# A decoder layer with a recurrent mixer, cross-attention and a ternary feed-forward part: first steps rearranged, feed-forward weights made ternary after the mixer's loop and turned by DMA, V copied from a template, attention placed ahead of the mixer's last work

## What was changed

In the first steps, ScalarE squares all of x before the first mixer step, and takes the magnitudes of the feed-forward weights while it would wait for the scan in steps 1 to 3; the scales of x come in three groups (4, 4 and 8 sequences); VectorE takes the attention's largest weights before XT of step 1, and forms the tables from them after step 2. The ternary forms of the three feed-forward weights move from mixer steps 3 and 4 to the mixer's last steps, and are written in blocks. Six DMA transposes, two a step in attention steps 5 to 7 of the DMA queue's order, replace 48 transposes on TensorE and six copies on VectorE and ScalarE. GpSimd fills one template at the start, and four DMA copies of 512 KB put it into the V buffers. Five attention steps instead of four stand between the mixer's last steps, three of them cut open or placed inside a mixer step, and the last output of the mixer is turned in a PSUM bank of its own.

```diff
+    ps_ot_last = psum16[:, 4, 512:512 + GP * P].rearrange("p (g c t) -> p g c t", g=G, c=DC)
...
     def group(n):
-        return slice(4 * n, 4 * n + 4)
+        return slice(4 * n, 4 * n + 4) if n < 2 else slice(8, 16)
     def x_squares(act, n):
         act.wait_ge(x_in[n], 16)
...
         act.wait_ge(xsq_done, n + 1)
     def x_rms(pool, n):
-        pool.wait_ge(xsq_done, n + 1)
-        nc.gpsimd.tensor_tensor(xvar[:, group(n)], xsq[:, group(n)], K.eps[:, 0:4], ALU.add).then_inc(xvar_done, 1)
+        pool.wait_ge(xsq_done, n + 1 if n < 2 else 4)
+        nc.gpsimd.tensor_tensor(xvar[:, group(n)], xsq[:, group(n)], K.eps[:, group(n)], ALU.add).then_inc(xvar_done, 1)
         pool.wait_ge(xvar_done, n + 1)
-        nc.gpsimd.tensor_tensor(xr[:, group(n)], xvar[:, group(n)], K.mhalf[:, 0:4], ALU.pow).then_inc(xr_done, 1)
+        nc.gpsimd.tensor_tensor(xr[:, group(n)], xvar[:, group(n)], K.mhalf[:, group(n)], ALU.pow).then_inc(xr_done, 1)
...
-    def factors(dve):
+    def weight_maxima(dve):
         dve.wait_ge(attn_in, 4 * 16)
         dve.tensor_reduce(big[:, 0:1], WqS[:], AX.XY, ALU.max, apply_absolute_value=True).then_inc(big_done, 1)
         dve.tensor_reduce(big[:, 1:2], WkvS[:, 0:D], AX.X, ALU.max, apply_absolute_value=True).then_inc(big_done, 1)
         dve.tensor_reduce(big[:, 2:3], ctx_all[:], AX.XY, ALU.max, apply_absolute_value=True).then_inc(big_done, 1)
+    def factors(dve):
...
-    def fill_values(pool, i):
-        nc.gpsimd.memset(V[i], 0.0).then_inc(V_filled, 1)
-        pool.wait_ge(V_filled, 2 * i + 1)
-        nc.gpsimd.memset(V[i].rearrange("p (g e) r -> p g (e r)", e=2)[:, :, HD:2 * R:R + R // 2], 1.0).then_inc(V_filled, 1)
-    return dict(sync=sync, gpsimd=gpsimd, scalar=scalar, vector=vector, tensor=tensor, fill_values=fill_values,
-                steps=Pipeline(B, 8, NB, 2), NCH=NCH, V_filled=V_filled, X2_done=X2_done, rq_done=rq_done, MT_done=MT_done, max_done=max_done,
+    def fill_values(pool):
+        nc.gpsimd.memset(VF[:], 0.0).then_inc(V_filled, 1)
+        pool.wait_ge(V_filled, 1)
+        nc.gpsimd.memset(VF[:].rearrange("p (g e) r -> p g (e r)", e=2)[:, :, HD:2 * R:R + R // 2], 1.0).then_inc(V_filled, 1)
+    def copy_values(sp, i):
+        sp.wait_ge(V_filled, 2)
+        sp.dma_start(V[i], VF[:]).then_inc(V_in[i], 16)
...
     def ternary(dve, n):
         wait(dve, ter_done, n)
         dve.tensor_scalar(low, raw[:, n], nthr[:, n:n + 1], None, ALU.is_lt).then_inc(low_done, 1)
         dve.wait_ge(low_done, n + 1)
-        dve.scalar_tensor_tensor(out=ter[:, n], in0=raw[:, n], scalar=thr[:, n:n + 1], in1=low,
-                                 op0=ALU.is_gt, op1=ALU.subtract).then_inc(ter_done, 1)
-    def transposes(pe, n):
-        pe.wait_ge(ter_done, n_w)
-        wait(pe, WT_done, n)
-        wait(pe, WT2_done, n)
+        blocks = "p (k b d) -> p b k d"
         for b in range(2):
-            for k in range(IC):
-                if n < 2:
-                    at, source = k * P, k * D + b * P
-                else:
-                    c, o = k // DC, k % DC
-                    at, source = c * D + o * P, o * I + (4 * b + c) * P
-                ins = pe.transpose(ps_t[b][:, at:at + P], ter[:, n, source:source + P], ident16[:])
-            ins.then_inc(T_done, 1)
-    def first_bank(dve, n):
-        dve.wait_ge(T_done, 2 * n + 1)
-        dve.tensor_copy(FW[:, 2 * n], ps_t[0]).then_inc(WT_done, 1)
-    def second_bank(act, n):
-        act.wait_ge(T_done, 2 * n + 2)
-        act.activation(FW[:, 2 * n + 1], ps_t[1], ACT.Copy).then_inc(WT2_done, 1)
-    return dict(loads=loads, magnitudes=magnitudes, total=total, thresholds=thresholds, ternary=ternary,
-                transposes=transposes, first_bank=first_bank, second_bank=second_bank, n_w=n_w,
-                ter_done=ter_done, WT_done=WT_done, WT2_done=WT2_done)
+            whole = [z.rearrange(blocks, b=2, d=P)[:, b] for z in (raw[:, n], low, ter[:, n])]
+            half = [z.rearrange("p (b k d) -> p b k d", b=2, d=P)[:, b] for z in (raw[:, n], low, ter[:, n])]
+            of, to = (whole, half) if n < 2 else (half, whole)
+            ins = dve.scalar_tensor_tensor(out=to[2], in0=of[0], scalar=thr[:, n:n + 1], in1=of[1],
+                                           op0=ALU.is_gt, op1=ALU.subtract)
+        ins.then_inc(ter_done, 1)
+    def turned(sp, n):
+        sp.wait_ge(ter_done, n + 1)
+        for b in range(2):
+            sp.dma_start_transpose(FW[:, 2 * n + b].rearrange("p (k q) -> p k q", q=P),
+                                   ter[:, n, b * IC * P:(b + 1) * IC * P]).then_inc(FW_in, 16)
...
-        BESIDE = 4
+        BESIDE = 5
+        TURN = 5
...
+                    if s < 2:
+                        for k in range(3) if s == 0 else (3,):
+                            sp.wait_ge(mixer["uo_done"], 2 * k + 2)
+                            attn["copy_values"](sp, k)
+                    if TURN <= s < TURN + ffw["n_w"]:
+                        ffw["turned"](sp, s - TURN)
...
-                mixer["x_rms"](pool, 0)
+                attn["fill_values"](pool)
+                for n in range(3):
+                    mixer["x_rms"](pool, n)
+                tables["gpsimd"](pool)
                 for s in range(mixer["steps"].first):
                     mixer["steps"].at(mix, s)
-                    if s == 0:
-                        mixer["x_rms"](pool, 1)
-                    if s == 1:
-                        mixer["x_rms"](pool, 2)
-                    if s == 2:
-                        mixer["x_rms"](pool, 3)
-                    if s == 1:
-                        tables["gpsimd"](pool)
                     if s == 2:
                         pool.wait_ge(tables["attn_in"], 4 * 16)
                 mixer["steps"].loop(pool, mix)
-                for k in range(2):
-                    pool.wait_ge(mixer["uo_done"], 2 * k + 2)
-                    attn["fill_values"](pool, k)
-                for k in range(BESIDE):
-                    mixer["steps"].at(mix, M_END + k)
-                    if k == 0:
-                        pool.wait_ge(tables["tables_done"], 1)
-                    if k == 1 or k == 2:
-                        pool.wait_ge(mixer["uo_done"], 6 if k == 1 else NG)
-                        attn["fill_values"](pool, k + 1)
+                def attend(k, low=True):
                     pool.wait_ge(mixer["Q_done"], k // 2 + 1)
-                    attn["steps"].at(att, k)
-                mixer["steps"].at(mix, M_END + BESIDE)
+                    attn["steps"].at(att, k, low=low)
+                mixer["steps"].at(mix, M_END)
+                pool.wait_ge(tables["tables_done"], 1)
+                attend(0)
+                mixer["steps"].at(mix, M_END + 1, before_scales=lambda: attn["steps"].at(att, 1, turn=False))
+                attend(1, low=False)
+                attn["steps"].at(att, 2, turn=False)
+                mixer["steps"].at(mix, M_END + 2, before_bias=lambda: attend(2, low=False))
+                attend(3)
+                mixer["steps"].at(mix, M_END + 3)
+                attend(4)
+                mixer["steps"].at(mix, M_END + 4)
                 for s in range(BESIDE, A_LOOP):
-                    pool.wait_ge(mixer["Q_done"], s // 2 + 1)
-                    attn["steps"].at(att, s)
+                    attend(s)
...
-                mixer["x_squares"](act, 0)
+                for n in range(4):
+                    mixer["x_squares"](act, n)
                 for s in range(mixer["steps"].first):
-                    mixer["steps"].at(mix, s)
-                    if s == 0:
-                        mixer["x_squares"](act, 1)
-                    if s == 1:
-                        mixer["x_squares"](act, 2)
-                    if s == 2:
-                        mixer["x_squares"](act, 3)
-                    if s < 2:
-                        ffw["magnitudes"](act, s)
-                    if s == 1:
-                        ffw["magnitudes"](act, 2)
+                    beside = (lambda n=s - 1: ffw["magnitudes"](act, n)) if 1 <= s <= 3 else None
+                    mixer["steps"].at(mix, s, before_cell=beside)
                 mixer["steps"].loop(act, mix)
                 att = attn["scalar"](act)
-                for k in range(BESIDE):
-                    mixer["steps"].at(mix, M_END + k)
-                    if k == 0:
-                        act.preload_act_table_set("exp_and_others")
-                    else:
-                        act.wait_ge(attn["V_filled"], 2 * k)
-                        ffw["second_bank"](act, k - 1)
+                def attend(k):
+                    if k > 0:
+                        act.wait_ge(attn["V_in"][k - 1], 16)
                     attn["steps"].at(att, k)
-                mixer["steps"].at(mix, M_END + BESIDE)
-                act.wait_ge(attn["V_filled"], 2 * BESIDE)
+                mixer["steps"].at(mix, M_END)
+                act.preload_act_table_set("exp_and_others")
```

(114 more changed lines are left out.)

49 lines of the change are left out of this document (38 added, 11 removed).

## The computation

```python
def _bitlinear(x, w):                       # mixer's four projections, weights 256x256
    xn = _rmsnorm(x)
    s = 127.0 / jnp.clip(jnp.max(jnp.abs(xn), axis=-1, keepdims=True), 1e-05, None)
    xq = jnp.clip(jnp.round(xn * s), -128.0, 127.0) / s
    ws = 1.0 / jnp.clip(jnp.mean(jnp.abs(w)), 1e-05, None)
    wq = jnp.clip(jnp.round(w * ws), -1.0, 1.0) / ws
    return jnp.einsum('bld,od->blo', xq, wq)

def _L0_attn_ref(x, Wi, Wf, Wg, Wo, g_norm_weight):        # the mixer
    f = sigmoid(_bitlinear(x, Wf))
    i = silu(_bitlinear(x, Wi)) * (1.0 - f)
    h = _hgrn_scan(i, f)                    # h[t] = f[t] * h[t-1] + i[t] along the sequence
    g = _bitlinear(x, Wg)
    return _bitlinear(_rmsnorm(g) * g_norm_weight * (h * sigmoid(h)), Wo)

def _L0_xattn_ref(x, ctx, pos, ctx_pos, Wq, Wkv, Wout, bout):    # 32 heads of 8
    q = rope(x @ Wq, pos); k, v = split(ctx @ Wkv); k = rope(k, ctx_pos)
    w = softmax(q k^T / sqrt(8))
    return (w v) @ Wout + bout

def _qlinear(x, w):                         # feed-forward, weights 1024x256 and 256x1024
    scale = jnp.mean(jnp.abs(w)) + 1e-5
    wq = jnp.clip(jnp.round(w / scale), -1.0, 1.0)
    s = jnp.max(jnp.abs(x), axis=-1, keepdims=True) / 127.0 + 1e-5
    xq = jnp.clip(jnp.round(x / s), -128.0, 127.0)
    return jnp.einsum('bsi,oi->bso', xq, wq) * s * scale

x = layernorm(x + _L0_attn_ref(x, ...))     # x is 16 x 128 x 256, f32
x = layernorm(x + _L0_xattn_ref(x, ctx, pos, pos, ...))    # ctx is 16 x 128 x 128
x = layernorm(x + _qlinear(silu(_qlinear(x, w_gate)) * _qlinear(x, w_up), w_down))
```

## Where the time went without the edit

| stretch, us | what runs | PE | DVE | ACT | POOL | PE clock | DMA |
|---|---|---|---|---|---|---|---|
| 20 to 30 | mixer, first step | 6.42 | 3.47 | 4.68 | 0.00 | 1.00 | 0.92 |
| 30 to 40 | mixer, second step, side work | 3.09 | 5.89 | 8.90 | 1.21 | 0.80 | 0.25 |
| 60 to 75 | mixer steps, ternary weights | 7.80 | 14.45 | 5.68 | 8.62 | 0.66 | 0.00 |
| 75 to 90 | mixer steps | 8.50 | 14.19 | 6.68 | 7.89 | 0.77 | 0.00 |
| 120 to 135 | mixer's end, first attention | 9.31 | 6.00 | 6.28 | 13.29 | 0.73 | 0.01 |
| 135 to 150 | the same | 9.97 | 7.49 | 4.13 | 10.92 | 0.77 | 0.44 |
| 150 to 170 | the same, weights turned | 11.64 | 7.29 | 4.87 | 10.03 | 0.57 | 0.19 |
| 190 to 285 | attention, steady | 79.17 | 85.72 | 73.65 | 74.48 | 1.00 | 0.45 |
| 310 to 384.7 | feed-forward | 57.33 | 61.01 | 60.82 | 42.92 | 0.93 | 0.09 |

### Its profile

How to read it: one execution, slowest core, us unless ns; L and a number is a source line. 1 busy time by engine, 2 the same in 40 slices (tenths; PEclk the granted TensorE clock), 3 DMA queues, 4 the chain that set the end, 5 groups by cost and what they waited for, 6 DMA issues and landing times.

```text
span 384.7 us, 9837 instructions
## 1 busy us (share of the span) xinstructions
PE 265.4 (69%) x3140; PEld 166.4 (43%) x3140; DVE 290.9 (76%) x643; ACT 238.8 (62%) x485; POOL 218.1 (57%) x531
## 2 busy tenths in 40 slices
PE   0254464747766545678888888888778677989862
PEld 0132242536554333444545455554445334645441
DVE  4926689998894543446988889899984568999972
ACT  4348264436665322246777887877776537999993
POOL 5201064464685986255777888888711223576773
PEclk9998566669998686566999999999998878999997
DMA  7992000000000033033367533333620000010111
GB/s 181 327 318 50 0 1 2 0 1 0 0 2 1 0 61 64 9 56 64 65 79 66 101 76 64 62 63 73 86 21 3 1 2 0 14 43 31 37 43 55
DMA packets 52595, 20.37 MB, mean 53 GB/s; under 512 B 41809, under 2 KB 51793, under 8 KB 52561
## 3 DMA queue, kind: packets, MB, share of 16 engines
q1 hardware_dynamic: 52560, 19.95, 24.5%
HBM read 9.32 MB, written 2.10 MB: 30 GB/s over the span
## 4 chain that ended last, share of the span: by engine, by line
PE 24%; DVE 19%; issue 10%; POOL 10%; ACT 5%; DMA 1%; DVEq 1%; POOLq 0%; ACTq 0%
DVE M L942 9%; PE psum L1052 5%; PE psum L1031 5%; PE psum L1086 4%; ACT PB L863 3%; PE psum L1120 3%; DVE region_q L1359 2%; PE psum L1384 2%; DVE habs L1368 1%; DMA region_t<-QA 1%; PE psum L373 1%; PE psum L1057 1%; DVE fxabs L1409 1%; DVE X L1372 1%; POOL frstd L1313 1%
## 5 line engine op out<-in xcount | busy, mean ns | idle before, releaser
L942 DVE TENSOR_REDUCE M<-psum 128x8 f32<-128x1024 f32 x64 | 77.7, 1213 | 19.9 <-PE psum L1052 19.6
L863 ACT ACTIVATE PB<-psum,exp_scale 128x1024 f32<-128x1024 f32 x64 | 71.5, 1117 | 24.5 <-PE psum L1057 23.5
L1086 PE MATMUL psum<-PB,region_g 128*32 128x128 f32 x1024 | 43.0, 286 | 5.1 <-issue 4.5
L1052 PE MATMUL psum<-kt,region_t 32*128 32x128 f16 x512 | 27.3, 228 | 21.2 <-DVE M L942 14.8
L1384 PE MATMUL psum<-FW,FXT 128*128 128x512 f16 x128 | 33.1, 405 | 6.2 <-DVE FXT L1364 3.9
L1052 PEld LDWEIGHTS psum<-kt,region_t 32*128 32x128 f16 x512 | 16.0, 97 | 47.9 <-DVE M L942 23.6
L1086 PEld LDWEIGHTS psum<-PB,region_g 128*32 128x32 f32 x1024 | 25.5, 111 | 11.4 <-issue 7.3
L1057 PE MATMUL psum<-region_t,kt 32*128 32x128 f16 x512 | 26.1, 222 | 1.0 <-ACT PB L863 1.0
L1359 DVE TENSOR_TENSOR region_q<-region_q,psum 128x512 f32<-128x512 f32 x32 | 20.6, 683 | 4.0 <-PE psum L1384 3.0
L1031 PE MATMUL psum<-WkvS,CT 128*128 128x512 f32 x32 | 22.8, 800 | 0.7 <-ACT CT L834 0.7
L1327 ACT ACTIVATE region_q<-psum,gs 128x512 f32<-128x512 f32 x32 | 20.4, 680 | 3.8 <-PE psum L1384 3.8
(11 more groups left out here) (211 smaller groups left out, 797.0 us busy)
## 6 DMA issues: line engine op xcount, KB each, us to landing
X<-in_x_dram SPq DMA_DIRECT2D x4, 512.0 KB, 8.3
out_dram<-X SPq DMA_DIRECT2D x16, 128.0 KB, 1.7
region_k<-in_L_ffn_w_gate_dram SPq DMA_DIRECT2D x1, 1024.0 KB, 11.1
region_k<-in_L_ffn_w_up_dram SPq DMA_DIRECT2D x1, 1024.0 KB, 9.4
region_k<-in_L_ffn_w_down_dram SPq DMA_DIRECT2D x1, 1024.0 KB, 10.3
CS<-in_ctx_dram SPq DMA_DIRECT2D x16, 64.0 KB, 2.2
region_w<-in_L_attn_Wi_dram SPq DMA_DIRECT2D x1, 256.0 KB, 3.8
region_w<-in_L_attn_Wf_dram SPq DMA_DIRECT2D x1, 256.0 KB, 3.3
```

The lines of the kernel that those rows point to most:

```text
L863: act.activation(PB[r % 2][:], ps_P, ACT.Exp, scale=exp_scale[:, 0:1]).then_inc(exp_done, 1)
L942: dve.tensor_reduce(M[:, j:j + 2, n:n + 4], ps_L, AX.X, ALU.max).then_inc(max_done, 1)
L1052: ins = pe.matmul(ps_L[:, b, k], QT[i][rows, n + k], KT[i][rows, n + k], start=True, stop=True, tile_position=(R * (j + b), 0))
L1086: ins = pe.matmul(ps_v[R * g:R * g + R, c], V[(ph - lag) % NB][:, h], PB[r % 2][:, g // 2, 2 * (g % 2) + e], start=(e == 0), stop=(e == 1) ...
```

## Timing with the edit

Faster: a run takes 4.3% less time than it did.

| | median, us | range, us | runs |
|---|---|---|---|
| before, same chip | 383.52 | 382.67 to 384.68 | 5 |
| after | 367.71 | 367.08 to 370.17 | 5 |

The ratio is 0.9565 with a 95% interval of 0.9513 to 0.9616: the kernel is 15.8 us faster, and the forecast of 365 us (354 to 376) was 2.7 us too low. A second series of the changed kernel on another chip gave 368.37 us beside 383.83 us, a ratio of 0.9629 (0.9574 to 0.9683). The span of the profiled execution fell from 384.7 to 368.5 us, by 16.2 us.

The account below looks back on a forecast made before the run. Limits by stretch: nothing full (30 to 43 us), VectorE (46 to 112), a chain through GpSimd, then waits (112 to 170). 382.8 - 6 - 10 - 5 - 3 + 4 + 2 = 364.8 us; predicted 365, range 354 to 376.

Parts of the forecast that it names:

- First steps: From 30 to 43 us: maximum beside other work, squares and magnitudes in ScalarE's waits, were to win about 6 us.
- Ternary passes out of the mixer: From 46 to 112 us, VectorE the limit: taking out 11.0 us of ternary forms was to win about 10 us.
- 4 lost at its end: Between 120 and 150 us: 11 us of ternary work come back to VectorE, 4 us of it on the path.
- Work taken off TensorE and GpSimd: From 112 to 170 us: TensorE's transposes with their copies, and GpSimd's memsets, leave; about 5 us on the path.
- attention drawn ahead: From 112 to 170 us: attention steps ahead of the mixer's last work were to give perhaps 3 us more.
- DMA transposes: In the attention: six transposes meet those of Q and K; with the copies of V, 2 us were charged.
- The strongest way to the other side: Mixer's end: slow strided ternary passes, then DMA transposes delaying three attention steps some 5 us each; near 387 us.

## Review

### Why the prediction was right in the sum, and where its terms missed

**The main cause.** The kernel became 15.8 us faster (383.52 to 367.71 us). The largest shown part is the rearranged start: with the first steps alone rearranged, the kernel took 378.68 us beside 386.25 us of the kernel before on that chip, 7.6 us less. With the weights turned by DMA, V copied from a template and the new attention order as well, it took 371.94 us on the same chip, 6.7 us less again. By the spans of single executions these two parts are worth 7.4 us (384.7 to 377.3) and 4.7 us (to 372.6), and taking the ternary passes out of the mixer's loop another 4.1 us (to 368.5), which makes 16.2 us. This last part is the least certain: the ratio to the kernel before is 0.9623 with the passes in the loop, and 0.9565 and 0.9629 in the two series without, which is from nothing to 2 us; by the medians of different chips it is 3.6 to 4.2 us, and the sign rests on the traces. It is also measured from a kernel with the three passes in a row; against their old places, spread out, it would be less, and the start worth more by as much.

**First steps: forecast 6 us, measured 7.4 to 7.6.** The forecast was that VectorE's and ScalarE's side work holds up the mixer. That was right: VectorE's wait of 4.38 us for the all-partition maximum and TensorE's of 10.01 us for the third group of sequences are gone, and the third group starts 12.3 us earlier. (The forecast spoke of the second group and said that nothing was full there; the wait stood in front of the third, and ScalarE was busy 8.90 of 10 us from 30 to 40 us.) In the kernel with only this part the lead was still 14.8 us at the fifth group and 5.2 us at the last. The loss lies where this kernel has the three ternary passes in a row (each makes -1, 0 or 1 of one feed-forward weight matrix, in VectorE operations): from the fifth to the sixth group it takes 23.30 us for 15.34 us in the kernel before. So the start alone may be worth more than 7.6 us.

**Ternary passes out of the mixer: forecast 10 us won there and 4 lost at its end.** In the kernel before VectorE was the limit as said, busy 50.99 of the 56.07 us between the third group and the last. But nearly all of the passes' time was to come back, and it did not: the changed kernel has 9.95 us less of VectorE's work in this stretch and is only 5.3 us shorter in it, since VectorE is then busy 41.04 of 50.76 us and its waits grow from 5.1 to 9.7 us (2.2 of them for TensorE's sum behind the thresholds of the ternary form, 0.3 before). Beside the changed kernel with the passes put back, in a row behind the fifth mixer step, the move wins 13.1 us, but that kernel takes 63.76 us for the stretch for which the kernel before takes 56.07 us, with 1.1 us more of VectorE's work. So the 10 us lie between two measurements, and neither shows them.

The size at the mixer's end was near. It was argued that VectorE has room there, busy 6.00 to 7.49 of 15 us. But the room isn't where it is needed. A pass stretches the GpSimd work beside it (1.58 us for an add that takes 0.72 us), the next `rstd` (GpSimd's one over the standard deviation) comes late, VectorE's normalised tile X1S after it, and TensorE stood 6.97 us for X1S, since its order is fixed. With the third pass moved behind the mixer that wait was 3.31 us, so about half of it is the pass and the rest the order's own. Without the passes the 13th row maximum of the attention came 6.3 us earlier (156.86 and 163.13 us), and the kernel took 363.93 us for 368.37: 4.4 us, close to the 4 us that were charged, though these were a guess. With the third pass moved the stretch in question was 2.8 us shorter and the next two sequences 3.4 us longer, and the time did not fall (371.11 us, interval of the ratio 0.9562 to 0.9723 against 0.9574 to 0.9683).

**Work taken off TensorE and GpSimd: forecast 5 us, and 3 us for attention drawn ahead, less 2 us for DMA, 6 us in all; measured together 4.7 us by the spans and 6.7 us by the medians (378.68 and 371.94).** The step that failed is the 3 us for the attention order: with the order put back the last row maximum came at 272.85 us for 272.59 us in the changed kernel, though the fifth had come 9.1 us later (a row maximum is VectorE's first work on a sequence's attention scores, four a sequence), and the ratio was 0.9507 (0.9429 to 0.9585), no worse than the 0.9565 of the changed kernel. What the new order gains early it gives back at once: from the fifth to the ninth row maximum it takes 18.6 us, and 11.8 us with the order put back. The part that stays belongs to the transposes, copies and fills; the template of V and the DMA transposes were not tried apart.

**DMA transposes: forecast 2 us as the cost of shared DMA engines; measured 1.4 to 3.1 us.** The size was right, and the reason was half of it. The two transposes of the feed-forward weights in front of the context load, 1.32 and 1.33 us in the DMA queue's order, delayed its issue; with the DMA engines full it then took 3.63 us to land for a median of 2.1 us. TensorE waited 1.64 us for it, and came out of the wait with a granted clock of 0.65 for 4 us, at which a group of 16 matmuls took 1.01 us for 0.57. This second cost, which the forecast had not named, is about half where it comes: in six traces with two transposes a step the sequence took 9.8 and 9.9 us where the clock stayed at 1.00, and 11.3 to 11.5 us where it fell, for a steady 8.4 us. With one transpose a step the changed kernel's stretch of 27.47 us took 24.75 us at a clock of 1.00, with the same bytes moved in all. So the cost comes from two in a row in front of the load, and not from the total work.

**The sum.** The terms missed to both sides and nearly cancelled: the start gave 1.4 to 1.6 us more than forecast, the passes by the spans 1.9 us less (4.1 for 6), the rest between 1.3 us less and 0.7 us more. That 364.8 us came out within 3 us of 367.71 is in part luck.

**The strongest way to the other side** had strided passes that run much slower. By the groups they took 12.6 us for 11.0: the time of one pass alone is 1.28 + 2.48 us for 1.28 + 2.35 us, and the rest is the time beside GpSimd. That risk was small.

### What to carry to other kernels

Idle time of an engine in a stretch is no place for moved work unless it lies between the right waits: look at what the engines beside it are doing in those very microseconds. Put extra DMA transposes one a step and not two in front of a load that the next step needs, as the queue issues in its order (to put them behind the load was not tried). Put moved work back for a test exactly where it had stood, or the test measures the new place too: three passes in a row made the mixer's stretch 63.76 us, where the kernel before had 56.07 us with the same three spread out. And judge a start moved ahead by a late event, not by the first that comes early: 12.3 us at the third group of the mixer were 7.4 us at the end.

### What the runs showed of the hardware

GpSimd and VectorE hold each other up while a ternary pass runs. GpSimd instructions of 0.51, 0.61 and 0.72 us took 1.49 to 1.59 us beside it, and returned to 0.51 us in the first instruction after it; the pass took 3.18 us beside them and 2.48 us where GpSimd was idle or in small work. The wait falls on TensorE as well where its order needs the late result: 6.97 us for X1S with the pass there, 3.31 us with the pass moved. The kernel before shows the same in the mixer: `rstd` of 128x2 elements took 2.65 and 2.71 us beside passes and 0.71 us alone. The Trainium skill, page "SBUF — State Buffer", section "SBUF: two separate sides", says that the port pair of VectorE and GpSimd is a lock held for a whole instruction, for VectorE's two-port modes and for its instructions with two SBUF inputs against GpSimd reads. By that rule a GpSimd instruction should wait about once per pass instruction, and the traces agree: beside the part of a pass that takes 3.18 us in two instructions, 1.59 us each, GpSimd's take 1.49 to 1.59 us. The first of the three, of 1.58 us, began beside the pass's first instruction, which has one SBUF input; no trace shows in which mode that one ran.

TensorE's clock can cost a second time behind a wait, and not always. Behind six waits for the context of 1.64 to 2.04 us the granted clock fell to 0.50 for some three microseconds in four traces, and the sequence took 11.3 to 11.5 us; it stayed at 1.00 in two, and the sequence took 9.8 and 9.9 us; the steady ones take 8.4 us. It also fell far from the DMA transposes. In the run with the attention order put back the profile has a granted clock of 0.53 from 264 to 267 us, after 1.00 up to 263 us, and TensorE's four matmuls of L1153 took 1.98 us there and 1.06 us eight microseconds before; that sequence took 9.6 us for 8.2. The run without ternary passes has the same in the same sequence, a clock of 0.50 from 258 to 261 us. In both, TensorE had waited 1.20 and 0.90 us for a row maximum shortly before. What made the clock fall there was not found.
